# Fp16 split output products of the experts, and new orders in the prologue and first periods

## The chip, the cores and the metric

The kernel is one program on one NeuronCore of a Trainium2 chip. The metric is the device time of one execution in microseconds. The profile names the engines: PE is TensorE (PEld its weight load), DVE is VectorE, ACT is ScalarE, POOL is GpSimd, and SP is SyncE, which issues most DMAs.

## What is computed

Four sequences (batches) of 512 tokens with 128 features pass through four blocks, each with a layernorm ahead and a residual after it. Inputs and outputs are fp32.

```
x = x + cross_attention(norm(x), ctx, ctx, mask)       # 16 heads of 8, 154 keys
x = x + ffn(norm(x))      # ternary weights, 8-bit activations: 128 -> 512, conv of 3 taps, silu, 512 -> 128
x = x + cross_attention2(norm(x), ctx; Wq, Wk, Wv, Wo and biases)
x = x + moe(norm(x))

def moe(x):
    z = project_to_ball(x @ Wp + bp)
    dist = arccosh(1 + 2 * |z - c_e|^2 / ((1 - |z|^2) * (1 - |c_e|^2)))    # 8 centroids
    the 2 nearest experts, softmax(-dist) as weights -> comb
    h = gelu(x @ W1[e] + b1[e])       # 128 -> 512, exact gelu
    y = h @ W2[e] + b2[e]             # 512 -> 128
    return sum over e of comb[e] * y
```

## The kernel before

All batches pass through one software pipeline of periods p = -1 to 3. In period p three batches are at work: batch a = p + 1 in its first attention and the first half of its FFN input, batch b = p in the rest of the FFN and in the second attention, and batch m = p - 1 in its choice of experts. Each engine has its own program (`period` at L866 for ScalarE, L1536 for VectorE, L2015 for TensorE; GpSimd and SyncE have loops over p), written out by hand; engines meet only in semaphores. So what stands next in an engine's list also waits for all that stands ahead of it. There are two halves of a period. In the first, the score pairs of batch a's first attention pass TensorE (score pair, L1846 to L1852), ScalarE (exponential, L830) and TensorE again (weighted values, L1868), while batch b's hidden layer is quantised and its projections made. In the second, VectorE takes the maxima of the second attention of batch b (`maxima`, L1437), twelve per batch, each over 128 x 924 or 128 x 616 token scores (L1894, L1900), and the second attention's score pairs follow. Where TensorE has nothing to do, `keep_busy` (L1640) gives it products whose results nobody reads.

The prologue, before the periods, brings batch 0 to its first maxima: `first_norm(0)` on VectorE (layernorm, then q split into a high and a low fp16 part, L1398 to L1406), `first_keys(0)` on GpSimd (L658: k_blocks, the keys repeated by head with zeros elsewhere, L645, and k_feat, the split features of the keys). Then VectorE writes memsets and sums of the ternary weights (`later_zeros`, L1028, `later_ones`, `sum_bitnet_weights`) and enters period -1.

The MoE is made in two ways. Batches 0 to 2 are sparse: the choices are sorted by expert (`sort_choices`), GpSimd scatters rows by indirect DMA (L627) to fifteen tiles of 128 slots of one expert each, and gathers the outputs back (L638). A slot tile has three steps: `in` (TensorE transposes the tile, ScalarE copies it, L752), `up` (16 fp16 products 128x128 in PSUM with a bias product, L1792 to L1795, then Gelu on ScalarE, L761), `down` (four fp32 products 128x128, L1805; the profile shows each as two instructions, x8). Down steps lag one tile behind the up steps, hidden tiles lie in two buffers. `SLOT_POINTS` (L119) says at which points of which period how many steps are put in: batch 0's slots ride between the second-layer maxima of period 2, those of batch 1 through period 3, and those of batch 2 after period 3. Batch 3 (`DENSE`) is made dense over all eight experts at the end: `hidden_step` (L1689) makes one of the 32 chunks of 128 hidden features (three fp16 products of 512 columns, L1698 to L1700, into one of two banks), Gelu with bias on ScalarE (L741), and `output_step` (L1705 on) one 128-token tile of one expert's output in fp32 (L1712, 8 instructions in the profile). Outputs begin after `LATE` = 3 experts of hidden steps, and a pair of one hidden and one output step alternates from then on. VectorE adds each expert's output times its weight (`expert_adds`, L1347; L1356).

The up products were already three fp16 products: the weight is scaled by 256 and split into ew1_hi and ew1_lo, and the normalised row into rows' high and low part (GpSimd, L614 and L616).

Constants for the centroids and the expert biases (`transpose_centroids`, L1144, `bias_rows`, L1329, `centroid_constants`, L1149) are made in period 0 between the second-layer maxima. The square of z for the distance to the centroids is GpSimd's (`square`, L605; L607), ahead of the residual with bias (x_bo, L685).

## Time and profile before

| | us |
|---|---|
| time, median of three runs | 547.44 (544.98 to 548.59) |
| profiled execution, its own time | 547.33 |
| its span, first to last instruction | 545.2 |
| TensorE busy in the span | 485.9 (89%) |
| VectorE busy | 341.4 (63%) |
| ScalarE busy | 270.5 (50%) |
| GpSimd busy | 100.7 (18%) |

The chain of work that ended last runs over TensorE for 58% of the span, VectorE for 28% and ScalarE for 9%. A busy share is an average over stages with different limits, so each stage is read for itself: where the engine with the longest list has no idle time, its own instructions set the length; where it waits, the last wait to end does. The rows of the timeline carry in brackets the idle time of the engine before the instruction and what released it. "x8" merges instructions of the same line that follow each other. Times of the timeline are from the start of the span.

### The profile page before, as it was taken

How to read it: one execution, taken by the hardware profiler on the slowest of the kernel's cores; microseconds unless marked ns; L12 is line 12 of the kernel's file. 1: busy time of each engine (PE TensorE's matmuls, PEld its weight loads, DVE VectorE, ACT ScalarE, POOL GpSimd, SP SyncE). 2: the span in 40 equal slices, each digit the busy share in tenths (PEclk: the TensorE clock that was granted, in tenths of full speed). 3: DMA queues.
4: the chain of work that ended last, by engine and by line, in shares of the span. 5: the costliest groups of instructions: out<-in, count | busy, mean ns of one | idle time of the engine just before them, and what ended most of it. 6: DMA issues, size and time to landing. Idle time of an engine off the chain costs nothing.

```text
span 545.2 us, 10180 instructions
## 1 busy us (share of the span) xinstructions
PE 485.9 (89%) x3677; PEld 278.7 (51%) x3677; DVE 341.4 (63%) x1088; ACT 270.5 (50%) x468; POOL 100.7 (18%) x111
## 2 busy tenths in 40 slices
PE   6799788997789999899998999799779889999996
PEld 2233333342234534234434888247657539877786
DVE  7894878849668888987987526136994323610232
ACT  1356153771673564574467355746343674454342
POOL 5000320003021010345010500081114140014000
PEclk9899989999899999999999799899968999999899
DMA  6690100002000002003000111210011410011000
GB/s 186 184 295 12 55 2 0 1 1 55 2 1 0 1 1 56 1 10 102 2 2 0 36 45 36 72 35 6 20 45 35 112 54 20 22 37 39 1 20 20
DMA packets 31975, 22.17 MB, mean 41 GB/s; under 512 B 5672, under 2 KB 28472, under 8 KB 31928
## 3 DMA queue, kind: packets, MB, share of 16 engines
q1 hardware_dynamic: 29528, 17.90, 11.6%
q0 software_dynamic: 1536, 3.15, 2.0%
q8 instruction: 32, 0.52, 0.4%
q10 hardware_dynamic: 864, 0.47, 0.3%
q14 instruction: 15, 0.12, 0.1%
HBM read 13.98 MB, written 7.54 MB: 39 GB/s over the span
## 4 chain that ended last, share of the span: by engine, by line
PE 58%; DVE 28%; ACT 9%; issue 3%; DMA 1%; ACTq 0%; DVEq 0%
PE ps L1868 8%; DVE q_feat L1437 7%; PE ps L1805 7%; PE ps L1712 6%; ACT probs L830 3%; PE ps L1644 3%; PE ps L1894 3%; PE ps L1900 2%; PE ps L1792 2%; PE ps L1793 2%; PE ps L1878 2%; PE ps L1795 2%; PE ps L1794 2%; PE ps L1849 2%; PE ps L1852 2%
## 5 line engine op out<-in xcount | busy, mean ns | idle before, releaser
L1437 DVE TENSOR_REDUCE q_feat<-ps 128x6 f16<-128x924 f32 (+1 forms) x96 | 93.6, 1015 | 40.7 <-PE ps L1894 30.4
L830 ACT ACTIVATE probs<-ps 128x1024 f32<-128x1024 f32 x80 | 77.8, 1026 | 18.0 <-PE ps L1852 11.5
L1644 PE MATMUL ps<-ones,ident 128*128 128x512 f16 x206 | 57.4, 399 | 6.1 <-DVE minus_round L1063 4.8
L1805 PE MATMUL ps<-ew,hidden 128*128 x360 | 53.3, 296 | 0.0
L1805 PEld LDWEIGHTS ps<-ew,hidden 128*128 128x128 f32 x360 | 46.7, 204 | 1.8 <-issue 1.0
L1792 PE MATMUL ps<-tile_hot,eb_rows 128*128 128x128 f16 x180 | 40.9, 227 | 3.1 <-ACT slot_t L752 3.1
L1793 PE MATMUL ps<-slot_t,ew_hi 128*128 128x128 f16 x180 | 41.1, 228 | 0.1
L752 ACT ACTIVATE slot_t<-ps 128x256 f16<-128x256 f16 x45 | 17.2, 383 | 48.0 <-PE ps L1779 47.9
L1794 PE MATMUL ps<-slot_t,ew_hi 128*128 128x128 f16 x180 | 40.9, 227 | 0.0
L1795 PE MATMUL ps<-slot_t,ew_lo 128*128 128x128 f16 x180 | 40.9, 227 | 0.0
L820 ACT ACTIVATE q_op<-ps 128x512 f16<-128x512 f16 x32 | 19.0, 593 | 43.2 <-PE ps L1915 43.2
L1894 PE MATMUL ps<-k_blocks,q_hi_t 64*128 64x462 f16 (+1 forms) x192 | 34.0, 352 | 6.8 <-DVE q_feat L1437 5.3
L1712 PEld LDWEIGHTS ps<-ew,probs 128*128 128x128 f32 x256 | 34.0, 197 | 6.1 <-ACT probs L741 2.1
L1868 PE MATMUL ps<-probs,v_main 128*32 128x512 f32 x256 | 36.6, 646 | 0.0
L741 ACT ACTIVATE probs<-ps,eb 128x512 f32<-128x512 f32 x32 | 21.9, 687 | 28.1 <-PE ps L1700 28.1
L1849 PE MATMUL ps<-q_op,k_main 32*128 32x512 f16 x128 | 23.5, 388 | 13.8 <-ACT probs L830 13.8
L1712 PE MATMUL ps<-ew,probs 128*128 128x128 f32 x256 | 34.5, 282 | 1.3 <-DVE y_sum L1356 1.3
L1868 PE MATMUL ps<-probs,v_rest 128*32 128x512 f32 x256 | 35.4, 627 | 0.0
L627 POOL DMA_INDIRECT slots_in<-rows,places x24 | 24.4, 1018 | 50.7 <-DVE tile_e L1290 44.1
L761 ACT ACTIVATE hidden<-ps 128x512 f32<-128x512 f32 x45 | 26.7, 594 | 13.4 <-PE ps L1795 13.4
L638 POOL DMA_INDIRECT y_back<-slots_out,places x24 | 24.6, 1025 | 44.2 <-DMA slots_out<-hidden 37.7
L1644 PEld LDWEIGHTS ps<-ones,ident 128*128 128x128 f16 x206 | 18.6, 101 | 25.7 <-issue 10.8
(307 smaller groups left out, 894.9 us busy)
## 6 DMA issues: line engine op xcount, KB each, us to landing
slot_rows<-slots_in SPq DMA_DIRECT2D x9, 256.0 KB, 3.4
slots_out<-hidden SPq DMA_DIRECT2D x9, 256.0 KB, 2.3
hidden<-moe_w_dram SPq DMA_DIRECT2D x1, 2048.0 KB, 9.2
slots_in<-slot_rows SPq DMA_DIRECT2D x2, 960.0 KB, 8.1
x_in<-x_dram SPq DMA_DIRECT2D x4, 256.0 KB, 2.8
out_dram<-y_sum SPq DMA_DIRECT2D x4, 256.0 KB, 2.2
slot_rows<-slots_in SPq DMA_DIRECT2D x3, 192.0 KB
slots_out<-hidden SPq DMA_DIRECT2D x3, 192.0 KB, 2.1
```

What stands on the lines that cost most here:

```text
L830: nc.scalar.activation(probs[:, slot:slot + 2, :], bank(2 * (k % 2), 2).rearrange("p (c t) -> p c t", c=2), ACT.Exp).then_inc(exped[l].sem, 1)
L1437: nc.vector.tensor_reduce(shift[:, :, h0:h0 + n], scores.rearrange("p s (h k) -> p s h k", k=KEYS), AX_X, ALU.max, negate=True).then_inc(m ...
L1644: nc.tensor.matmul(bank(i), ident16[:], ones16[:].unsqueeze(1).broadcast_to([P, TILES, P]), start=True, stop=True)
L1712: mm = nc.tensor.matmul(bank(6 + e % 2)[:, t * D:(t + 1) * D], dense_hidden[:, e % 2, c, t * P:(t + 1) * P], ew2[:, e, c], start=(c == 0), ...
L1792: nc.tensor.matmul(dst[:, cols], eb1_rows[:, c], hot, start=True, stop=False)
L1793: nc.tensor.matmul(dst[:, cols], w_high, x_high, start=False, stop=False)
L1794: nc.tensor.matmul(dst[:, cols], w_high, x_low, start=False, stop=False)
L1795: mm = nc.tensor.matmul(dst[:, cols], w_low, x_high, start=False, stop=True)
L1805: mm = nc.tensor.matmul(slot_out_bank(m, k)[:, at:at + D], slot_hidden[:, k % 2, c], ew2_flat[:, c * D:][:, bass.ds(first_of[m, k], D)], s ...
L1849: mm = nc.tensor.matmul(dst, k_main[l][rows, g], q_op[rows, g], start=True, stop=(l == 1))
L1868: mm = nc.tensor.matmul(bank(4 + g % 2)[quad, :], values[:, 4 * g + j, :], probs[:, n % RING, :], start=(c == 0), stop=(c == 1), tile_posi ...
L1894: mm = nc.tensor.matmul(bank(2 * (m % 2) + s)[:, 0:n * KEYS], q_hi_t[rows, t * P:(t + 1) * P], k_blocks[l][rows, h0:h0 + n, :].rearrange(" ...
```

## The change

It has six parts.

1. *Fp16 output products.* W2 is scaled by 256 and split into ew2_hi and ew2_lo, as W1 was. It is loaded later (by SyncE, once ew1_lo is made). ScalarE makes the high part and the scaled weights (16 copies of 128x512 between the maxima of period 1), GpSimd makes the low part (eight subtractions, ahead of its first keys of batch 3). The hidden activations are split too: ScalarE computes a Gelu a second time into fp16 for the high part, and a subtraction makes the low part. For slots of batches 0 and 1 VectorE subtracts (`slots_at` is new there), for batch 2 GpSimd does. A down step is 12 fp16 products, lags two tiles behind the up steps, and hidden tiles lie in three buffers. For the dense batch, the hidden banks are four instead of two, `LATE` counts 6 chunks; the high part is ScalarE's for chunks below 8 and the even ones (20 of 32), VectorE's cast for the others (12); the low part is GpSimd's for chunks below 8 and for 23, 27 and 31 (11), VectorE's for 21. Outputs lag three chunks more, the additions of the last expert are per tile with a bank for each.
2. *Prologue.* GpSimd makes the constants that `keep_busy` needs first, and two value operands; its first k_blocks wait for the layernorm instead of running beside it. VectorE's memsets, ones and weight sums go behind the first twelve maxima. `keep_busy` gets 12 instead of 22. Keys of the next batch are loaded earlier, into a second ctx_k, and GpSimd's work on them begins after x1 is out instead of after q's input is quantised.
3. *Period 0.* Bias transposes, centroid transposes and products, and VectorE's constants from them go from the second-layer maxima to the first half, between score pairs. Key operands, values and key features of batch 1 move into period 0.
4. *The square of z* goes from GpSimd to ScalarE.
5. *End of a period p >= 0.* VectorE runs first_norm of the next batch, then low_input and bias_keys_values; TensorE and ScalarE finish the fourth weighted values and copy before the next batch's keys.
6. *Slots of batch 2* start one step earlier, at a new point of period 3, and other counts stand at the points.

The core of the diff:

```diff
@@ SyncE
+            load_keys(1)
...
-            sp.dma_start(ew2[:], moe_w2.rearrange("e (c p) d -> p e c d", p=P)).then_inc(s_exp_rest, 16)
+            load_x(1)
+            sp.wait_ge(s_ew1_lo, 1)
+            sp.dma_start(ew2_raw, moe_w2.rearrange("e (c p) d -> p e c d", p=P)).then_inc(s_exp_w2, 16)
@@ GpSimd
+            nc.gpsimd.memset(ones16[:], 1.0).then_inc(s_sort_pool, 1)
-            pool.wait_ge(s_sort_pool, 2)
-            def square(m):
-                wait(pool, z_out, m, 1)
-                nc.gpsimd.tensor_tensor(z_sq[:], zc[:, :, 0:D], zc[:, :, 0:D], ALU.mult).then_inc(z_squared.sem, 1)
...
                 if b:
+                    wait(pool, kf_t[0], b - 1, 1)
+                    features(b, 0, ctx_k[b % 2][:])
+                    wait(pool, s_tok[0], b - 1, 3 * TILES)
+                    blocks(0, ctx_t[b % 2][:, 0:KEYS])
                     wait(pool, mask_loaded, b, 32)
-                blocks(0, ctx_t[b % 2][:, 0:KEYS])
...
                 else:
+
+                    wait(pool, ln_out[0], b, TILES)
+                    blocks(0, ctx_t[b % 2][:, 0:KEYS])
...
+            def low_output_weights():
+
+                for e in range(EXPERTS):
+                    pool.wait_ge(s_ew2, 2 * (e + 1))
+                    nc.gpsimd.tensor_tensor(ew2_lo[:, e], ew2_raw[:, e], ew2_hi[:, e], ALU.subtract).then_inc(s_ew2_lo, 1)
+
+            def slot_lows(m, tiles):
+
+                for k in tiles:
+                    wait(pool, slot_g, m, 2 * k + 2)
+                    nc.gpsimd.tensor_tensor(slot_g_lo[:, k % 3], slot_hidden[:, k % 3], slot_g_hi[:, k % 3],
+                                            ALU.subtract).then_inc(slot_low[m].sem, 1)
...
-            square(DENSE)
+            slot_lows(DENSE - 1, range(SLOT_TILES))
+            dense_lows(n for n in LOW_ON_POOL if n < 2 * CH)
             gather(DENSE - 1)
+            dense_lows(n for n in LOW_ON_POOL if n >= 2 * CH)
@@ ScalarE
-                    if e >= 2:
-                        wait(act, y_mm, 0, e - 1)
-                    nc.scalar.activation(dense_hidden[:, e % 2, c], hidden_bank(n), ACT.Gelu, bias=eb1[:, n:n + 1],
+                        wait_lows(act, n - 2 * CH)
+                    nc.scalar.activation(dense_hidden[:, at], hidden_bank(n), ACT.Gelu, bias=eb1[:, n:n + 1],
                                          scale=1.0 / W1_SCALE).then_inc(gelu.sem, 1)
+                    if n in HIGH_ON_SCALAR:
+                        if e >= 2:
+                            wait(act, y_mm, 0, TILES * (e - 1))
+                        nc.scalar.activation(dense_hi[:, at], hidden_bank(n), ACT.Gelu, bias=eb1[:, n:n + 1],
+                                             scale=1.0 / W1_SCALE).then_inc(high_act.sem, 1)
...
+                        nc.scalar.activation(slot_hidden[:, k % 3], made, ACT.Gelu,
+                                             scale=1.0 / W1_SCALE).then_inc(slot_g.sem, 1)
+                        if k >= 3:
+                            wait(act, slot_y, m, k - 2)
+                        elif m:
+                            wait(act, slot_y, m - 1, SLOT_TILES)
+                        nc.scalar.activation(slot_g_hi[:, k % 3], made, ACT.Gelu,
+                                             scale=1.0 / W1_SCALE).then_inc(slot_g.sem, 1)
...
+                        if p == 1 and n < EXPERTS:
+                            output_weights(n)
@@ VectorE
             first_norm(0)
-            later_zeros()
-            later_ones()
-            sum_bitnet_weights()
             for p in range(-1, BATCH):
...
+                    sum_bitnet_weights()
+                    later_zeros()
                     make_bitnet_weights()
+                    later_ones()
...
+                if second and not choice:
+                    bias_rows()
+                    transpose_centroids()
+                    centroid_constants()
...
                     if a + 1 < BATCH:
                         first_norm(a + 1)
+                    if p >= 0:
+                        low_input(a)
+                    bias_keys_values(a)
...
-            expert_adds(range(4))
-            slot_adds(DENSE - 1)
-            expert_adds(range(4, EXPERTS))
+            for e in range(2, EXPERTS):
+                dense_halves(e)
+                expert_adds(range(e - 2, e - 1))
+                if e == EXPERTS - 2:
+                    slot_adds(DENSE - 1)
+            expert_adds(range(EXPERTS - 2, EXPERTS))
@@ TensorE
                 for c in range(CH):
+                    g_high, g_low = (g[:, e % 2 * CH + c, t * P:(t + 1) * P] for g in (dense_hi, dense_lo))
+                    nc.tensor.matmul(dst, g_high, ew2_hi[:, e, c], start=(c == 0), stop=False)
+                    nc.tensor.matmul(dst, g_high, ew2_lo[:, e, c], start=False, stop=False)
+                    mm = nc.tensor.matmul(dst, g_low, ew2_hi[:, e, c], start=False, stop=(c == CH - 1))
+                mm.then_inc(y_mm.sem, 1)
...
-            keep_busy(22, 4)
+            keep_busy(12, 4)
...
-            expert_steps(range(CH), range(0))
-            expert_steps(range(CH, late), range(late - CH))
+            expert_steps(range(LATE), range(0))
             weight_transposes(DENSE)
+            expert_steps(range(LATE, 2 * CH), range(1))
             bias_products(DENSE)
-            expert_steps(range(late, CH * EXPERTS), range(late - CH, CH * (EXPERTS - 1)))
-            expert_steps(range(0), range(CH * (EXPERTS - 1), CH * EXPERTS))
+            expert_steps(range(2 * CH, CHUNKS), range(1, TILES * EXPERTS))
```

## Rows read from the trace of the kernel before

**Rows 1.** Stretches: length; PE, weight load, DVE, ACT, POOL busy; clock; DMA share; GB/s

```profile
33.30:53.70 20.40, 19.64 (x131) 6.51 (x129) 13.29 (x40) 13.99 (x16) 0.00 (x0) 1.00 0.41 115
...
210.20:245.90 35.70, 32.10 (x215) 12.35 (x212) 31.71 (x94) 19.73 (x37) 12.00 (x13) 0.95 0.09 26
...
360.40:411.00 50.60, 41.87 (x378) 32.58 (x378) 38.24 (x156) 21.59 (x49) 14.14 (x14) 0.89 0.11 30
...
447.00:484.90 37.90, 35.63 (x425) 33.48 (x424) 17.50 (x88) 18.16 (x39) 1.03 (x1) 1.00 0.11 30
...
sum 545.20, PE 485.92 PEld 278.75 DVE 341.39 ACT 270.51 POOL 100.74; mean PE 28.58 PEld 16.40 DVE 20.08 ACT 15.91 POOL 5.93
```

**Rows 2.** Timeline of VectorE (start us, length us, operation), prologue and border to period 0

```profile
6.08 2.16 DVE L1005 TENSOR_SCALAR rstd<-newton 128x4 int32<-128x4 int32 x1
...
12.76 0.69 DVE L1406 TENSOR_TENSOR q_feat<-q_f,q_hi 128x512 f16<-128x512 f32 x1
...
20.10 3.08 DVE L1437 TENSOR_REDUCE q_feat<-ps 128x6 f16<-128x924 f32 x3
...
57.34 0.17 DVE L1005 TENSOR_SCALAR rstd<-newton 128x4 int32<-128x4 int32 x1
```

**Rows 3.** Timeline of GpSimd, its first key blocks and the square of z:

```profile
5.97 2.24 POOL L645 TENSOR_TENSOR k_blocks<-ctx_t,half_blocks 128x1232 f16<-128x1232 f32 x1 [1.42 <-DMA ctx_k<-ctx_km_dram]
...
191.39 1.04 POOL L607 TENSOR_TENSOR z_sq<-zc 128x512 f32<-128x512 f32 x1 [18.42 <-DVE zc L1172]
```

**Rows 4.** Timeline of VectorE, period 0, period 1 and the end:

```profile
125.23 0.17 DVE L1146 COPY cent_t<-ps 128x8 f32<-128x8 f32 x1 [0.62 <-PE ps L2214]
...
127.33 9.09 DVE L1437 TENSOR_REDUCE q_feat<-ps 128x4 f16<-128x616 f32 x10
138.29 0.17 DVE L1152 TENSOR_SCALAR c_norm<-ps 128x8 f32<-128x8 f32 x1 [1.87 <-PE ps L2227]
...
191.42 1.03 DVE L1005 TENSOR_SCALAR rstd<-newton 128x4 int32<-128x4 int32 x1
...
468.55 0.69 DVE L1193 TENSOR_REDUCE r<-z_sq 128x4 f32<-128x512 f32 x1 [1.15 <-POOL z_sq L607]
...
479.78 0.19 DVE L1253 TENSOR_TENSOR comb<-weighted 128x32 f32<-128x32 f32 x1
...
541.06 1.13 DVE L1356 SCALAR_TENSOR_TENSOR y_sum<-ps,comb,y_sum 128x128 f32<-128x128 f32 x4 [2.60 <-PE ps L1712]
```

**Rows 5.** Timeline of TensorE, period 0, border to the second half:

```profile
146.79 0.73 PE L1650 MATMUL ps<-ident,x_whole 128*128 128x128 f32 x4 [1.77 <-DVE x_whole L1475]
147.45 1.94 PE L1868 MATMUL ps<-probs,v_main 128*32 128x512 f32 x8
...
153.74 1.07 PE L1868 MATMUL ps<-probs,v_main 128*32 128x512 f32 x8
```

**Rows 6.** Groups by line and form: busy us, mean ns, idle before

```profile
L761 ACT ACTIVATE hidden<-ps 128x512 f32<-128x512 f32 x45 | 26.7, 594 | 13.4 <-PE ps L1795 13.4
...
L616 POOL TENSOR_TENSOR rows<-xn,rows 128x512 f16<-128x512 f32 x3 | 3.5, 1150 | 0.3
```

**Rows 7.** Timeline of TensorE, one slot tile and the dense experts:

```profile
456.64 0.22 PE L1792 MATMUL ps<-tile_hot,eb_rows 128*128 128x128 f16 x1
...
457.48 0.22 PE L1795 MATMUL ps<-slot_t,ew_lo 128*128 128x128 f16 x1
...
505.29 1.77 PE L1712 MATMUL ps<-ew,probs 128*128 128x128 f32 x8 [1.34 <-DVE y_sum L1356]
...
510.10 1.05 PE L1712 MATMUL ps<-ew,probs 128*128 128x128 f32 x8
...
511.63 1.05 PE L1712 MATMUL ps<-ew,probs 128*128 128x128 f32 x8
```

**Rows 8.** Timeline of ScalarE, copies of two slot tiles that follow each other:

```profile
477.43 0.38 ACT L752 ACTIVATE slot_t<-ps 128x256 f16<-128x256 f16 x1 [1.13 <-PE ps L1779]
...
479.44 0.38 ACT L752 ACTIVATE slot_t<-ps 128x256 f16<-128x256 f16 x1 [1.14 <-PE ps L1779]
```

356 lines of the change are left out of this document (241 added, 115 removed).

## The prediction

> **What bounds the kernel now.** I read the page first, then the busy time by stretch, then the timelines of each engine at the stage borders, and last the groups of instructions by form. The stretches [rows 1] show TensorE busy for 485.92 of 545.20 us, in every stage but a few the engine whose work follows itself without a gap. The gaps sit where VectorE holds the chain: the first maxima start only at 20.10 us [rows 2], the stretch 210.20 to 245.90 has 3.6 us of TensorE idle, 360.40 to 411.00 has 8.7 us at a mean granted clock of 0.89. In the stretch of pure slots, 447.00 to 484.90, TensorE is busy 35.63 of 37.90 us while VectorE has 17.50 and ScalarE 18.16: there only TensorE's own products set the time. So a saving in matmuls counts nearly in full late, a saving on VectorE counts in the prologue and in the first periods.
>
> All differences below are against the profiled execution, 547.33 us with a span of 545.20 (2.1 us lie around it). The median of the three runs, 547.44, is 0.1 above.
>
> **A. Prologue, -6.3 us.** The first layernorm ends with the low part of q at 12.76 + 0.69 = 13.45 us; the maxima start at 20.10 [rows 2]. The 6.65 us between are memsets and weight sums, which the change puts behind the first twelve maxima or (two value operands) on GpSimd; the scores that the maxima read wait for none of that. The change also makes GpSimd's k_blocks (5.97, 2.24 us) [rows 3] wait for the layernorm: the VectorE step at 6.08, started beside it, took 2.16 us where the same step at 57.34 took 0.17 [rows 2], and I estimate that the steps behind it, beside the rest of GpSimd's key work, lose as much again. So q is ready about 3.5 earlier, k_blocks ends near 11 instead of 8.2, and the maxima can start near 12.3: 7.8 earlier. I take 6.3, as the clock of the early products is not sure and k_feat's constants follow later. Bounds: the moved VectorE work (about 6 us) must fit in 33.30 to 53.70, where VectorE is busy 13.29 of 20.40 [rows 1], 7.1 spare, filled to about 19.4; if GpSimd's early keys of batch 1 slow it, up to 3 us come back. Range -3 to -8. At the border to period 0 the layernorm no longer meets k_blocks, but TensorE now waits for kv before the next keys: -0.6 (-1.5 to +0.5).
>
> **C. Period 0, -5.8 us.** In the second layer VectorE makes constants between maxima: from 124.61 to 127.33 2.7 us, and from 136.42 to 139.09 2.7 us more (1.87 of it idle, waiting for three products) [rows 4]. Both leave this place. Then TensorE waits 1.77 us for x_whole, and its next eight value products take 1.94 where 1.07 is usual, at the lower of the two clocks; the eight behind them are alike [rows 5]: 1.77 + 1.7. Sum 8.9; of the last two I count 1.6 of 3.5, since the key operands now come ahead of them: -7.0. In the first half the same constants (some 3 us of VectorE, seven small products) now lie between score pairs, where ScalarE's exponentials set the pace and most is covered: +1.2. Range -3 to -8.
>
> **D, E, F. Periods 1 to 3, +0.3 us together.** Period 1, first half: the square of z leaves GpSimd. Its 1.04 us at 191.39 met VectorE's step at 191.42, which took 1.03 us instead of 0.17 [rows 2 to 4]; x_bo, behind it on GpSimd, likely met the next. With both some 1.9 us of VectorE come free, of which TensorE waited for little: -0.5. Second half: ScalarE makes the high and the scaled weights, 16 copies of 128x512 at about 0.55, with overlap, (a Gelu of that size takes 0.594 [rows 6]; a bound from below is nothing to the path, from above the whole 9.5), 8.8 us in 35.70 where it is busy 19.73 [rows 1]: beside the path. GpSimd makes eight low parts at 1.15 (its one subtraction of that size [rows 6]), 9.2 us ahead of the next keys; the keys are pushed onto VectorE's Newton steps, which costs 2.3, of which 1.5 shows. Period 2: fifteen slots with 12 fp16 products for 8 fp32 passes (below), but ScalarE's second Gelu: -1.5. Period 3, first half: VectorE is the chain (38.24 of 50.60 us [rows 1]) and gets the low parts of eight slots at 0.69 (its subtraction at 12.76 [rows 2]), 5.5 us, of which 3.7 lie ahead of a wait of TensorE, less the 1.9 of the square: +1.8; then -1.0 in the rest. Sum: -0.5 + 1.5 - 1.5 + 1.8 - 1.0 = +0.3. Range -4 to +7.
>
> **G. Slots and the dense experts, -10.1 us.** A down or output product is 8 fp32 instructions now; at the tail output products and the three of a hidden chunk repeat every 1.53 us (510.10 to 511.63) [rows 7]: 3 x 0.215 = 0.64 and 0.89. Twelve fp16 products need 12 x 0.056 = 0.67: the sixteen of an up product start from 456.64 to 457.48 [rows 7]. Saved: 0.22 per slot and per output step, 32 x 0.22 = 7.0 us in the dense part. In pure slots the cadence is 2.01 us (477.43 to 479.44 on ScalarE [rows 8]). ScalarE's loop per slot becomes copy 0.28, Gelu 0.55, second Gelu 0.59 and about 0.4 of latency to the next: 1.82 us, against TensorE's 2.01 - 0.22 = 1.79. So ScalarE stands level with TensorE and nearly all is kept: some 16 slots in the stretch to 484.90 [rows 1] lose 0.19 each, 3.0. The dense part is 484.90 to 541.06 [rows 1, 4], 56.2 us. Its 32 pairs are 49.1 us; the rest (weights transposed, the bias, the start, a wait of 1.34 at 505.29 [rows 7] and slow products behind it) 7.1. After: 42.1 for the pairs; 1.7 for transposes; at the start ScalarE must do both Gelus of eight chunks, about 1.28 us (twice 0.594 [rows 6] and a bias) where TensorE needs 0.64; five of them are not covered by other products, so +3.0; before the last expert TensorE waits for VectorE, which does the eight slot adds (2.2, as four adds take 1.13 [rows 4]) behind that expert's halves, and for GpSimd's low part 31, +3.5. Sum 50.3, and with the same short start (0.2) 50.5: -5.7. The last adds go tile by tile: 0.35 instead of 1.13 [rows 4], -0.8. Earlier start -0.6. Together -10.1. Range -14 to -5.
>
> *The port between VectorE and GpSimd.* The rows show VectorE's steps with two operands in SBUF, or fast forms, standing still while GpSimd runs [rows 3, 4]. The Trainium skill, "SBUF — State Buffer", section "SBUF: two separate sides", calls this shared pair "an exclusive lock, not a bandwidth split"; the trace agrees, with 2.16 us for a step of 0.17. That speaks against this change, since 15 GpSimd subtractions now run beside the 50 routing steps of the last batch; it is the first rival.
>
> **Sum.** -6.3 - 0.6 - 5.8 + 0.3 - 10.1 = -22.5; 547.33 - 22.5 = 524.8.
>
> **Rivals.** (1) *The routing chain meets GpSimd* (chance 0.15). 15 subtractions of 1.15 us come once per 1.9 us, and VectorE's ~52 routing steps of 0.2 us wait in between: the chain, 11.4 us from 468.55 to 479.97 [rows 4], becomes 21 at worst. It starts near the old 468.5, shifted with all else, and is needed when weights are transposed, now right after six chunks, near 487 - 3. Up to 21 it overruns by 5, with a late comb_t, a clock dip: +5 to +8, about 531. For it: the rows of the square. Against it: only about half of VectorE's steps meet an instruction. By the skill's page named above, this is how it would go.
>
> (2) *ScalarE or VectorE gives the products' gain wholly back* (0.15): slots stay at 2.01 and the dense pair stays near 1.5, since ScalarE's 20 second Gelus and VectorE's 12 casts (0.43) and 21 subtractions alternate with waits. Then G is 0 to -2 and E 0: about 535.
>
> (3) *The prologue's gain returns* (0.15): VectorE's moved 6 us do not fit ahead of the denominator at 53.7, and half of A and C is lost: +6, about 530.
>
> (4) *Better* (0.14): slots get all 0.22, no stall before the last expert, and C in full: -7, about 517.
>
> (5) *The other side* (0.03): ScalarE's second Gelus land on the path. They are 45 x 0.594 + 20 x 0.64 = 39.5 us [rows 6]. All that isn't product work gives -6.3 - 0.6 - 5.8 + 1.8 - 1.4 = -12.3 (the +0.3 above without the slots' -1.5, and G's last two terms); the products save 77 x 0.22 = 16.9. It decides where more than 29.2 of the 39.5, three quarters, stand on the path; if all do, the time is +10.3, 558. Against it: ScalarE is busy 18.16 of 37.90 in the slots and TensorE's next transposes wait for the first Gelu only in part [rows 1].
>
> **How the numbers follow.** The forecast has 0.38; with it, rivals 1 to 3 (530 to 535) and 4 (517) give faster by over 1%, less 0.04 of them that end within 1% where two of 1 to 3 meet; 5 is slower. The range 512 to 536 takes the forecast's own sum of bounds (each part to its better or worse end, not all at once: about 517 to 533) and the rivals 1 to 4; it leaves out 5, and the ends of 2 and 4, some 2 in 10. A difference of about 1%, 5.5 us, is what a measurement of this kernel can tell from no change: faster by more 0.93, within it 0.04, slower by more 0.03.
>
> **What would show it.** Step A: first maxima near 12.5 instead of 20.10, and k_blocks beginning after the normalisation. C: no idle before the layernorm of the second layer in period 0. D: z_sq on ScalarE, VectorE's step beside it 0.17. G: twelve products in about 0.67; slots near 1.82 apart; hidden and output pairs near 1.31 in the middle; a gap of TensorE before the last expert of some 2.4 us. The forecast is wrong if TensorE waits for ScalarE in each slot, if the steps of routing grow to 0.4 us and TensorE waits ahead of the weight transposes, or if the denominator of the first attention comes later than 47.

## The result, and the profile after

| | before | after |
|---|---|---|
| time, median | 548.02 us (544.98 to 549.07) | 541.19 us (540.09 to 542.3) |
| ratio | 1 | 0.9884 (95%: 0.9839 to 0.993) |
| span of the profiled execution | 545.2 | 540.5 |
| mean granted clock | 0.961 | 0.946 |
| TensorE, VectorE, ScalarE, GpSimd busy | 485.9, 341.4, 270.5, 100.7 | 478.3, 372.6, 309.6, 138.9 |

The change gains 1.2%, where 4.1% was forecast (22.5 us), and 541.19 us lies above the forecast's range of 512 to 536; the span is 4.7 us shorter. Cut at the same landmarks (VectorE's reciprocal of each attention's denominator, the first product of the dense experts, the end), the two spans and those of four experiments divide so (us):

| stretch | before | after | forecast change | measured change | e1 | e2 | e4 | e9 |
|---|---|---|---|---|---|---|---|---|
| prologue and first attention of batch 0 | 53.8 | 46.2 | -6.3 | -7.5 | 45.0 | 44.9 | 44.9 | 44.9 |
| to the first attention of batch 1 | 66.7 | 68.8 | +0.6 | +2.2 | 68.6 | 67.8 | 68.5 | 68.7 |
| second half of period 0 | 40.0 | 34.3 | -7.0 | -5.8 | 34.3 | 34.3 | 34.3 | 34.3 |
| period 1 | 85.5 | 86.5 | +1.0 | +1.0 | 86.2 | 83.9 | 84.6 | 83.9 |
| period 2, first half | 49.8 | 49.8 | 0 | 0 | 49.7 | 49.7 | 49.7 | 49.7 |
| period 2, slots of batch 0 | 64.7 | 67.8 | -1.5 | +3.1 | 64.8 | 64.4 | 63.5 | 64.5 |
| period 3 | 88.0 | 95.2 | +0.8 | +7.3 | 94.4 | 90.2 | 93.6 | 85.9 |
| slots of batch 2, to the dense start | 36.8 | 38.5 | -3.6 | +1.7 | 36.5 | 34.2 | 34.5 | 34.5 |
| dense experts to the end | 60.0 | 53.3 | -6.5 | -6.7 | 53.2 | 54.1 | 51.6 | 53.0 |
| span | 545.2 | 540.5 | -22.5 | -4.7 | 532.8 | 523.4 | 525.3 | 519.2 |

Each column is one profiled execution, and the same code does not take the same time in each: the prologue of the changed kernel takes 44.9 to 46.2 us (after, e1, e3, e6), its slots of batch 0 take 66.4 to 68.1 (after, e3, e6), the dense part of the kernel before 60.0 and 58.4 (e11), that of e4 and e9 51.6 and 53.0. So a single entry is good to some 1.5 us, and the profiled execution after (542.3 us) is the longest of its four.

Everything up to period 1, and the dense part in its sum, went about as forecast. 17.8 us are missing, and nearly all of them (16.4) lie in three rows: both stretches of slots and period 3.

The busy time by stretch after (columns as in [rows 1]):

```profile
12.98:46.23 33.25, 32.42 (x208) 12.20 (x207) 29.58 (x73) 18.71 (x30) 8.62 (x10) 0.97 0.53 153
...
388.00:448.70 60.70, 48.46 (x431) 30.13 (x432) 31.26 (x90) 32.49 (x60) 16.20 (x16) 0.78 0.19 55
448.70:480.00 31.30, 28.63 (x388) 24.71 (x385) 20.34 (x60) 20.54 (x46) 13.89 (x12) 1.00 0.07 19
...
sum 540.50, PE 478.28 PEld 263.02 DVE 372.63 ACT 309.63 POOL 138.91; mean PE 26.57 PEld 14.61 DVE 20.70 ACT 17.20 POOL 7.72
```

The clock is 0.78 over the sixty microseconds of period 3 from 388 on, and VectorE is busy 29.58 of 33.25 us in the prologue's second stretch, the first row here. Span times (one less the mean clock) is 21.3 us before and 29.2 after: 7.9 us more of full clock were lost, against 12.6 us that the rest of the kernel gained.

VectorE in the prologue, answering to [rows 2]:

```profile
6.12 0.17 DVE L1136 TENSOR_SCALAR rstd<-newton 128x4 int32<-128x4 int32 x1
...
9.33 2.61 DVE L1563 TENSOR_TENSOR q_feat<-q_f,q_hi 128x512 f16<-128x512 f32 x1
12.98 1.13 DVE L1596 TENSOR_REDUCE q_feat<-ps 128x6 f16<-128x924 f32 x1 [1.04 <-PE ps L2087]
...
46.23 0.56 DVE L1603 RECIPROCAL denom<-ps 128x64 f32<-128x64 f32 x1 [0.41 <-PE ps L2065]
```

The step at 6.12 takes 0.17 us where it took 2.16, the first maximum starts at 12.98 and not at 20.10, and the first denominator comes at 46.23, 0.41 us after VectorE's list was through (45.83). The subtraction at 9.33 now meets k_blocks and takes 2.61 instead of 0.69; it lies beside TensorE's wait for k_blocks.

VectorE's denominators and the kv step of period 0, answering to [rows 4, 5]:

```profile
115.07 0.56 DVE L1603 RECIPROCAL denom<-ps 128x64 f32<-128x64 f32 x1 [1.02 <-PE ps L2065]
...
141.62 0.69 DVE L1585 TENSOR_TENSOR kv<-ps,kv_bias 128x512 f32<-128x512 f32 x1
149.32 0.56 DVE L1603 RECIPROCAL denom<-ps 128x64 f32<-128x64 f32 x1 [7.01 <-PE ps L2065]
```

From 115.07 to 149.32 are 34.25 us; it was 40.02. The wait of 3.12 us for kv's products is gone and 7.01 of idle stand before the denominator: VectorE no longer bounds this half.

A slot of batch 2, TensorE's output products and ScalarE's copies of the slots that follow, answering to [rows 7, 8]:

```profile
470.52 0.22 PE L1992 MATMUL ps<-ew_hi,hidden 128*128 x1
470.64 0.22 PE L1993 MATMUL ps<-ew_lo,hidden 128*128 x1
470.69 0.22 PE L1994 MATMUL ps<-ew_hi,hidden 128*128 x1
470.75 0.22 PE L1992 MATMUL ps<-ew_hi,hidden 128*128 x1
```

```profile
470.34 0.38 ACT L858 ACTIVATE slot_t<-ps 128x256 f16<-128x256 f16 x1 [1.22 <-PE ps L1963]
...
472.63 0.38 ACT L858 ACTIVATE slot_t<-ps 128x256 f16<-128x256 f16 x1 [0.93 <-PE ps L1963]
...
474.89 0.38 ACT L858 ACTIVATE slot_t<-ps 128x256 f16<-128x256 f16 x1 [0.41 <-PE ps L1963]
```

The copies are 2.29 and 2.26 us apart. They were 2.01. The product pairs start 0.055 apart only within a group; the group of three repeats after 0.23 us instead of 3 x 0.056 = 0.17.

The clock in period 3, before and after:

```profile
395.00:404.00 9.00, 6.06 (x54) 5.38 (x54) 8.09 (x48) 4.98 (x15) 0.00 (x0) 0.77 0.21 59
404.00:412.00 8.00, 6.53 (x47) 4.46 (x47) 4.83 (x15) 2.11 (x5) 4.88 (x5) 0.50 0.11 35
412.00:420.00 8.00, 8.00 (x80) 6.99 (x78) 4.42 (x5) 3.09 (x8) 3.11 (x4) 0.91 0.12 36
```

```profile
388.00:397.00 9.00, 4.28 (x51) 3.84 (x52) 8.33 (x43) 3.22 (x9) 0.00 (x0) 0.63 0.06 17
397.00:405.00 8.00, 6.06 (x46) 3.69 (x44) 6.84 (x23) 3.41 (x9) 3.37 (x4) 0.56 0.23 70
405.00:413.00 8.00, 6.56 (x51) 5.23 (x49) 3.73 (x5) 3.28 (x7) 4.62 (x5) 0.65 0.13 46
413.00:422.00 9.00, 9.00 (x100) 7.03 (x97) 4.42 (x6) 3.24 (x8) 0.00 (x0) 0.74 0.01 2
```

Before, the lower level (a granted clock of 0.50 is 1.2 of 2.4 GHz) held for about 14 of these us; after, for some 24. What TensorE did as the clock fell:

```profile
388.67 0.40 PE L2010 MATMUL ps<-ident,q_hi 128*128 128x128 f16 x4 [2.93 <-DVE q_hi L1561]
...
392.17 0.27 PE L1992 MATMUL ps<-ew_hi,hidden 128*128 x1 [2.35 <-DVE hidden L1390]
...
396.59 0.21 PE L1920 MATMUL ps<-chosen_any,before 128*128 128x32 f16 x1 [1.70 <-DVE chosen_any L1371]
```

It stood idle 2.93 us for the high part of the second attention's q, 2.35 us for a slot's low part on VectorE, 1.70 us for the choices.

The tail: TensorE's two waits in the dense part, and VectorE in the routing of the last batch.

```profile
494.27 0.23 PE L1897 MATMUL ps<-ew_hi,probs 128*128 128x128 f16 x1 [1.73 <-POOL probs L772]
...
532.98 0.23 PE L1897 MATMUL ps<-ew_hi,probs 128*128 128x128 f16 x1 [2.40 <-POOL probs L772]
```

```profile
467.51 0.69 DVE L1321 TENSOR_REDUCE r<-z_sq 128x4 f32<-128x512 f32 x1 [0.70 <-ACT z_sq L893]
...
469.23 1.15 DVE L1141 SCALAR_TENSOR_TENSOR r<-r 128x4 f32<-128x4 f32 x1
...
484.56 0.19 DVE L1381 TENSOR_TENSOR comb<-weighted 128x32 f32<-128x32 f32 x1
```

The chain that ran from 468.55 to 479.97 now runs from 467.51 to 484.75: six of its steps of 0.16 to 0.19 us take 1.06 to 1.19, for the seven subtractions of 1.15 us that GpSimd starts in that time. No row of TensorE waits for this chain. It does wait for the layernorm ahead of it, in which two steps of 0.16 us (at 458.15 and 460.27) take 1.09 and 1.01 beside GpSimd's subtractions at 458.08 and 460.08:

```profile
462.48 0.66 PE L1830 MATMUL ps<-ident,xn 128*128 128x128 f32 x4 [1.67 <-DVE xn L1555]
```

The kernel before, e2 and e4, which have no subtractions of GpSimd there, have no such wait.

### The profile page after: what moved, and what is told of

The parts are those of the page before. It is cut to its first block, busy times and chain, and to the rows that moved or that the text cites. A ratio compares the mean times of both kernels' runs of the same rounds, so it can differ in the third digit from the quotient of the medians.

```text
span 540.5 us, 11220 instructions
## 1 busy us (share of the span) xinstructions
PE 478.3 (88%) x3967; PEld 263.0 (49%) x3967; DVE 372.6 (69%) x1145; ACT 309.6 (57%) x553; POOL 138.9 (26%) x148
## 4 chain that ended last, share of the span: by engine, by line
PE 58%; DVE 23%; ACT 12%; issue 4%; POOL 1%; DMA 1%; POOLq 0%; ACTq 0%; DVEq 0%
PE ps L2055 11%; DVE q_feat L1596 7%; ACT probs L952 4%; PE ps L1824 3%; PE ps L2039 3%; PE ps L2065 3%; PE ps L2036 2%; PE ps L1977 2%; PE ps L2081 2%; PE ps L1976 2%; PE ps L1993 2%; PE ps L2087 2%; ACT L898 2%; PE ps L2033 2%; PE ps L1992 2%
## 5 line engine op out<-in xcount | busy, mean ns | idle before, releaser
L1824 PE MATMUL ps<-ones,ident 128*128 128x512 f16 x188 | 53.2, 400 | 5.6 <-DVE minus_round L1191 4.8
L1977 PE MATMUL ps<-slot_t,ew_hi 128*128 128x128 f16 x180 | 42.1, 234 | 0.1
L1978 PE MATMUL ps<-slot_t,ew_hi 128*128 128x128 f16 x180 | 41.3, 229 | 0.0
L1992 PE MATMUL ps<-ew_hi,hidden 128*128 x180 | 37.9, 227 | 3.6 <-DVE hidden L1390 2.3
L683 POOL DMA_INDIRECT slots_in<-rows,places x24 | 24.5, 1022 | 59.4 <-DVE tile_e L1445 52.8
L1390 DVE TENSOR_TENSOR hidden<-hidden 128x512 f16<-128x512 f32 x30 | 20.4, 690 | 26.9 <-ACT hidden L876 26.9
L1993 PE MATMUL ps<-ew_lo,hidden 128*128 x180 | 38.1, 226 | 0.1
L1994 PE MATMUL ps<-ew_hi,hidden 128*128 x180 | 38.1, 227 | 0.0
L2055 PE MATMUL ps<-probs,v_rest 128*32 128x512 f32 x256 | 36.5, 645 | 0.0
L701 POOL TENSOR_TENSOR k_blocks<-k_t,half_blocks 128x1232 f16<-128x1232 f32 x4 | 9.0, 2244 | 102.1 <-DVE kv L1585 102.1
L959 ACT ACTIVATE o_t<-ps 128x512 f32<-128x512 f32 x32 | 19.1, 598 | 26.7 <-PE ps L2055 26.5
```

Of the source, the lines that this page charges most:

```text
L1824: nc.tensor.matmul(bank(i), ident16[:], ones16[:].unsqueeze(1).broadcast_to([P, TILES, P]), start=True, stop=True)
L1977: nc.tensor.matmul(dst[:, cols], w_high, x_high, start=False, stop=False)
L1978: nc.tensor.matmul(dst[:, cols], w_high, x_low, start=False, stop=False)
L1992: nc.tensor.matmul(dst, g_high, w_high, start=(c == 0), stop=False)
L1993: nc.tensor.matmul(dst, g_high, w_low, start=False, stop=False)
L1994: mm = nc.tensor.matmul(dst, g_low, w_high, start=False, stop=(c == CH - 1))
```

## The experiments

All ratios are against the kernel before. e1 to e4, e5 to e8 and e9 to e11 ran together.

**e1: constant weight addresses in the slots.** Two rivals for the slots: TensorE's instruction stream, or ScalarE's loop with the low part behind it.

```diff
-  w_high, w_low = (w[:, c * P:][:, bass.ds(first, P)] for w in ew1_flat)
+  w_high, w_low = (w[:, c * P:(c + 1) * P] for w in ew1_flat)
...
-  w_high, w_low = (w[:, c * D:][:, bass.ds(first_of[m, k], D)] for w in ew2_flat)
+  w_high, w_low = (w[:, c * D:(c + 1) * D] for w in ew2_flat)
```

> The changed kernel, with the weight address of every slot product a constant (expert 0's weights for all slot tiles, so the outputs of the sparse batches are not the reference's). Work, shapes and waits are the same; the register instructions that compute addresses between TensorE's products go. In the changed kernel a pure slot of batch 2 takes 2.26 us (copies at 470.34, 472.63, 474.89, 477.11) although ScalarE is idle 0.9 us and GpSimd 1.1 us in each, and the products start 0.055, 0.055, 0.115 us apart by threes. Theory (TensorE's instruction stream is the bound: fp16 products with computed addresses come slower than it multiplies): slots at 1.80 to 1.90 us, the time about 10 us shorter than the changed kernel, near 531. Rival (the loop over ScalarE's two Gelus and the low part is the bound): slots stay at 2.2 to 2.3, the time at 541.

Measured: 535.81 us (531.32 to 537.09), ratio 0.9782 (0.9717 to 0.9847). TensorE and ScalarE in a slot:

```profile
465.40 0.22 PE L1992 MATMUL ps<-ew_hi,hidden 128*128 128x128 f16 x1
465.45 0.22 PE L1993 MATMUL ps<-ew_lo,hidden 128*128 128x128 f16 x1
465.51 0.22 PE L1994 MATMUL ps<-ew_hi,hidden 128*128 128x128 f16 x1
465.56 0.22 PE L1992 MATMUL ps<-ew_hi,hidden 128*128 128x128 f16 x1
```

```profile
465.43 0.38 ACT L858 ACTIVATE slot_t<-ps 128x256 f16<-128x256 f16 x1 [0.45 <-PE ps L1963]
...
467.25 0.38 ACT L858 ACTIVATE slot_t<-ps 128x256 f16<-128x256 f16 x1 [0.45 <-PE ps L1963]
```

The same products now start every 0.055 us throughout, and the copies are 1.82 us apart. So the 2.26 us are TensorE's instruction stream. In the changed kernel TensorE's list has two register instructions for each three products of an output step (register, product, register, product, product), and in the up step two for each four products. The trace of the changed kernel has them, in the queue of the weight loads (`PEldq`), 180 at each line; that of e1 has none at these lines:

```profile
L1993 PEldq ALU_OP  x180: 32/32/32, 296.9 to 487.0; - x180
```

By their rows the sixteen of a slot (twelve of 32 ns, four of 46) come to 0.57 us, and e1 took 0.44 us out of a slot. The fp32 output step of the kernel before has one such instruction of 37 ns for each product of 0.22 us. That it covers them, and that twelve short products leave no time for theirs, is a reading of these rows and not a separate measurement. The up step, whose code did not change, slows as well: its sixteen products start from 471.20 to 472.20, 1.00 us, where [rows 7] had 0.84. That the register instructions and not some other cost of a computed address are the cause is not separated by this run.

The time came out 5.4 us below the changed kernel, about half of the 10 expected, and with single times from 531.32 to 537.09 us the ratio is not clear of the changed kernel's (0.9839 to 0.993). In the profile the slots of batch 2 shorten by 1.9 us and those of batch 0 by 3.0 (1.6 against e3, whose slots are the changed kernel's). Both together take 101.3 us, against 106.3 after and 101.5 before: with the pace that the forecast had counted on, the slots are level with the kernel before, not 5.1 us faster. One part of the rest is seen: TensorE now waits 3.09 us for the same layernorm (1.67 after), and the clock behind the wait is 0.74 and 0.83 for 8 us. Period 3 stayed long (94.4), so the slots' rate is not its cause.

**e2: the change without its part 1.** One fp32 W2, no second Gelu, no low parts; everything else as in the change.

```diff
-        ew2_hi = sb("ew2_hi", [P, EXPERTS, CH, D], F16)
-        ew2_lo = sb("ew2_lo", [P, EXPERTS, CH, D], F16)
+        ew2 = sb("ew2", [P, EXPERTS, CH, D])
...
-                    nc.tensor.matmul(dst, g_high, ew2_hi[:, e, c], start=(c == 0), stop=False)
-                    nc.tensor.matmul(dst, g_high, ew2_lo[:, e, c], start=False, stop=False)
-                    mm = nc.tensor.matmul(dst, g_low, ew2_hi[:, e, c], start=False, stop=(c == CH - 1))
+                    mm = nc.tensor.matmul(dst, dense_hidden[:, e % 2 * CH + c, t * P:(t + 1) * P], ew2[:, e, c],
+                                          start=(c == 0), stop=(c == CH - 1))
```

> The changed kernel without its part 1: slots' and dense products in fp32 from one fp32 W2, no second Gelu, no low parts, no split weights; all else of the change stays (down steps two behind, four hidden banks, additions per expert). Theory (part 1 gains 7 us in the dense part and loses 3 in the slots of batch 0, about 7 in period 3 and 2 in the slots of batch 2): 541 + 7 - 12 = 536, faster than the changed kernel. Rival, as forecast (part 1 gains some 11): 551, slower than the kernel before.

Measured: 527.19 us (525.38 to 529.57), ratio 0.9652 (0.9601 to 0.9703). Without part 1 the change is 14 us faster than with it, more than the 5 expected. The dense part was the surprise. The hidden products of two chunks that follow each other, with an output step between:

```profile
489.34 0.38 PE L1855 MATMUL ps<-rows,ew_hi 128*128 128x512 f16 x1
...
490.88 0.38 PE L1855 MATMUL ps<-rows,ew_hi 128*128 128x512 f16 x1
```

They are 1.54 us apart, the old pace [rows 7], against 1.32 with fp16. Yet the dense part takes 54.1 us, 5.9 less than before and 0.7 more than with fp16. The 5.9 us are the order's (weight transposes right after six chunks, four banks, additions by tile): no wait of 1.34 us, no products at the lower clock behind it, no additions of 1.13 at the end. The lower clock alone was some 1.6 of them: in e11, which has the dense part of the kernel before, it stayed at 1.00 and the part took 58.4. Fp16 saves 32 x 0.22 = 7 us of products and gives 6.3 back; the rows that show where are ScalarE's two Gelus for each of the first eight chunks, TensorE's waits of 1.73 and 2.40 us, and the clock (0.97 against 1.00). Period 1 is 2.6 us shorter without the splitting of W2, the slots of batch 0 3.4, period 3 5.0, the slots of batch 2 4.3.

**e3: filler products ahead of the waits of period 3.**

```diff
+                    if p == DENSE:
+                        keep_busy(10, 3)
                     q_transposes(b, 1)
+                if p == DENSE:
+                    keep_busy(9, 3)
                 slots_at(p, "key_features")
...
+                    if p == DENSE:
+                        keep_busy(5, 3)
                     rank_choices(m)
```

> The changed kernel with 24 products that nobody reads (5.2 us of TensorE) ahead of three waits of period 3, where TensorE stood idle 2.93, 2.35 and 1.70 us. In the changed kernel the granted clock is 0.63 from 388 to 397, 0.56 to 405, 0.65 to 413 and 0.74 to 422; before it was 0.77 from 395 to 404, 0.50 to 412, 0.91 to 420. Theory (period 3's loss of 7 us is that longer stretch at the lower clock, begun by TensorE's idle time): clock near 1 from 388 on, the stretch 388 to 448.7 some 6 us shorter, time about 535. Rival (the loss is VectorE's longer chain itself): the same 541, or up to 2 more.

Measured: 540.24 us (537.96 to 544.31), ratio 0.9888 (0.9857 to 0.992): no difference to the changed kernel (0.9884) within the intervals. Period 3 took 92.6 us, 2.7 less, in the profiled execution; the clock held at 1.00 to 393 and then fell all the same (0.53 from 396 to 400). Two waits, of 1.33 and 1.61 us, were left. By itself this decides nothing.

**e4: slots in fp32, the dense batch in split fp16.** Both forms of W2 don't fit side by side, so ew2 stays fp32 (scaled by 256), and its parts are made in the tail in buffers that are free by then.

```diff
+        ew2 = sb("ew2", [P, EXPERTS, CH, D])
...
+        ew2_hi = o_t[:].rearrange("p g t -> p (g t)").bitcast(F16).rearrange("p (e c d) -> p e c d", e=EXPERTS, c=CH)
+        ew2_lo = [q_op[:].rearrange("p g t -> p (g t)").rearrange("p (e c d) -> p e c d", e=4, c=CH),
+                  q_feat[:].rearrange("p t h f -> p (t h f)").rearrange("p (e c d) -> p e c d", e=4, c=CH)]
...
+                        if m == DENSE - 1 and 5 <= k < 5 + EXPERTS:
+                            high_output_weights(k - 5)
...
-                            nc.tensor.matmul(dst, g_high, w_high, start=(c == 0), stop=False)
-                            nc.tensor.matmul(dst, g_high, w_low, start=False, stop=False)
-                            mm = nc.tensor.matmul(dst, g_low, w_high, start=False, stop=(c == CH - 1))
+                            mm = nc.tensor.matmul(dst, slot_hidden[:, k % 3, c],
+                                                  ew2_f32[:, c * D:][:, bass.ds(first_of[m, k], D)],
+                                                  start=(c == 0), stop=(c == CH - 1))
```

> The changed kernel with the slots' output products back in fp32 (one Gelu, no low part) and only the dense batch in split fp16; W2 stays fp32 and is split in the tail into buffers that are free by then (8 copies on ScalarE, 8 subtractions on GpSimd). Theory (fp16 pays only where addresses are constant): dense part 53 us as in the changed kernel, slots of batch 2 at 2.0 us, slots of batch 0 31.9 us as before, period 3 near the kernel before (88 us): 541 - 12 = 529. Rival (slots gain by fp16 too, and period 3's loss has another cause): 541 to 545.

Measured: 527.49 us (527.12 to 527.93), ratio 0.9646 (0.9609 to 0.9683). The slots come back (63.5 and 34.5 us) and the dense part is 51.6, 2.5 better than in fp32 (e2). But as a whole e4 is level with e2 (0.9652), and e9, with the same code in the dense part and the same wait of 2.40 us ahead of the last expert, takes 53.0. The clock behind that wait is the difference (e4 first, then e9):

```profile
518.70:523.70 5.00, 2.85 (x48) 2.68 (x48) 2.77 (x10) 0.00 (x0) 0.62 (x1) 1.00 0.04 11
```

```profile
511.20:516.20 5.00, 4.32 (x48) 4.18 (x48) 2.42 (x9) 0.00 (x0) 0.62 (x1) 0.66 0.02 5
```

So fp16 in the dense part is worth 2.5 us where the clock stays up behind the wait, and 0.7 to 1.0 where it falls, as it did after and in e9. Period 3 did not come back: 93.6 us, with no low part of a slot left on VectorE. Its clock:

```profile
388.00:396.00 8.00, 6.06 (x44) 4.13 (x42) 5.23 (x17) 2.61 (x8) 4.26 (x5) 0.50 0.09 28
396.00:404.00 8.00, 7.23 (x41) 5.65 (x40) 2.62 (x3) 2.31 (x5) 3.70 (x4) 0.50 0.12 41
...
420.00:439.20 19.20, 15.75 (x106) 4.96 (x107) 2.20 (x9) 13.77 (x18) 8.21 (x8) 0.82 0.33 98
```

So the low parts on VectorE are not most of what makes period 3 long, and on period 3 the rival was right: its loss has another cause.

**e5: the first k_blocks beside the layernorm again.** The wait for the norm is taken out.

```diff
-                    wait(pool, ln_out[0], b, TILES)
                     blocks(0, ctx_t[b % 2][:, 0:KEYS])
```

> The changed kernel with the first k_blocks of GpSimd starting as soon as the keys are there again, beside the first layernorm. Theory (VectorE stands still while GpSimd's instruction runs): VectorE's step of 0.17 us at 6.12 takes about 2.2 us, q comes 2 to 3.5 us later, the first maxima start at 13 to 14.5 us instead of 12.98, as k_blocks itself is ready 3 us sooner (TensorE waited 1.75 us for it at 11.49); first denominator 45.5 to 47.5 instead of 46.23: the net is within 1.5 us of nothing. Rival (the wait for the norm is what gained in the prologue): the first denominator 3 us or more later.

Measured: 545.35 us (543.63 to 547.6), ratio 0.9977 (0.995 to 1.0003). VectorE:

```profile
5.95 1.72 DVE L1550 TENSOR_SCALAR newton<-mean_var 128x4 f32<-128x4 f32 x1
...
16.07 1.13 DVE L1595 TENSOR_REDUCE q_feat<-ps 128x6 f16<-128x924 f32 x1 [2.37 <-PE ps L2086]
```

A step of 0.17 us takes 1.72, the first maximum starts at 16.07, 3.1 us later than with the wait, and the first denominator at 49.18 instead of 46.23. The rival was right: of the 7.5 us gained in the prologue 3.0 hang on this wait. The whole kernel loses 4.2 us by it (0.9977 against 0.9884).

**e6: low part 31 on VectorE, slot additions last.**

```diff
-LOW_ON_POOL = [n for n in range(CHUNKS) if n < 2 * CH or n >= 5 * CH and n % CH == CH - 1]
+LOW_ON_POOL = [n for n in range(CHUNKS) if n < 2 * CH or n in (23, 27)]
...
                 expert_adds(range(e - 2, e - 1))
-                if e == EXPERTS - 2:
-                    slot_adds(DENSE - 1)
+            slot_adds(DENSE - 1)
             expert_adds(range(EXPERTS - 2, EXPERTS))
```

> The changed kernel with the low part of chunk 31 on VectorE instead of GpSimd and the eight slot additions behind the last expert's halves. In the changed kernel TensorE waits 2.40 us ahead of the last expert's first product. Theory (that wait is the slot additions, 2.37 us, in VectorE's list ahead of the last halves): the wait falls to 0.3 or less, the dense part shortens by 1.5 to 2.2 us, as the additions now stand nearer the end. Rival (ScalarE's Gelus set it): wait still above 1.5 us.

Measured: 541.61 us (539.98 to 542.8), ratio 0.9898 (0.9866 to 0.993).

```profile
533.29 0.22 PE L1896 MATMUL ps<-ew_hi,probs 128*128 128x128 f16 x1 [2.60 <-DVE y_sum L1513]
```

The wait of 2.40 us stayed, at 2.60; its releaser is now an addition of VectorE (the output bank of the last expert but two). The theory was wrong, and the rival fits: VectorE's halves for the last expert stand ahead of the additions that free the bank, and in this run VectorE itself waits 1.47 us for ScalarE within those halves.

**e7: e4 with e6's edit and VectorE's casts for the first eight chunks too.**

```diff
-HIGH_ON_VECTOR = [n for n in range(CHUNKS) if n >= 2 * CH and n % 2]
-LOW_ON_POOL = [n for n in range(CHUNKS) if n < 2 * CH or n >= 5 * CH and n % CH == CH - 1]
+HIGH_ON_VECTOR = [n for n in range(CHUNKS) if n % 2]
+LOW_ON_POOL = [n for n in range(CHUNKS) if n < 2 * CH and n % 2 == 0 or n in (23, 27)]
```

> The kernel of the tail split (slots' output products in fp32, dense in fp16) with e6's edit, and with VectorE's casts for all odd chunks, the first eight among them, whose low parts VectorE makes too, so that ScalarE and GpSimd have four of these eight. In the tail split TensorE waits 1.56 us for the first low parts and 2.39 ahead of the last expert. Theory: both waits go, ScalarE's first eight chunks take 6.9 us instead of 9.1, dense part 51.6 to 48.5, time about 524. Rival (TensorE is bound by the Gelus' rate elsewhere): the same 527.

Measured: 530.78 us (527.83 to 531.97), ratio 0.9704 (0.9655 to 0.9753), where 524 was expected: slower than e4 by the medians, though the intervals overlap. Neither wait went. TensorE's wait for the first low parts grew from 1.56 to 2.39 us, and the dense part took 52.8 instead of 48.5. VectorE:

```profile
480.70 1.34 DVE L1398 CAST probs<-probs 128x512 f16<-128x512 f32 x1
482.14 1.52 DVE L1405 TENSOR_TENSOR probs<-probs 128x512 f16<-128x512 f32 x1
```

The cast of 0.42 takes 1.34 us and the subtraction of 0.69 takes 1.52, beside GpSimd's subtractions at 480.24 and 481.97. The kernel holds several edits at once; these rows say that shared work between the two engines is slow, not how much of the 3.3 us against e4 each edit has.

**e8: e7 with filler, between the score pairs of period 3 too.** To e3's three places comes a fourth.

```diff
+                    if p == DENSE:
+                        keep_busy(10, 3)
                     q_transposes(b, 1)
+                if p == DENSE:
+                    keep_busy(9, 3)
                 slots_at(p, "key_features")
...
+                    if p == DENSE:
+                        keep_busy(5, 3)
                     rank_choices(m)
...
                     for k in range(2, 5):
+                        if p == DENSE:
+                            keep_busy(2, 7)
                         score_pair(b, 1, k)
```

> e7's kernel with products that nobody reads ahead of three waits of period 3 (24 of 512 columns) and between the score pairs of its second attention (6). In the tail split the granted clock was 0.81 from 380 to 388, 0.50 to 404, 0.91 to 412 and 0.82 from 420 to 439, which is 12 us of full clock lost; e3's filler brought the first stretch from 0.57 to 0.87. Theory: period 3 shortens by 3 to 6 us against e7, time about 520. Rival (the filler stands in the way or the clock falls anyway): the same as e7 within 1 us.

Measured: 525.51 us (523.65 to 526.99), ratio 0.9607 (0.9568 to 0.9646), 5.3 us faster than e7. Period 3 after the x of the feed-forward: 69.2 us against 74.8.

**e9: e4 with the same filler** (e8's diff, word for word).

> The tail split (e4) with e8's filler products in period 3. Theory (the clock after TensorE's idle time is what period 3 pays for; e8's filler took it from 74.8 to 69.2 us): period 3 from 74.8 to about 69, time 522 to 524, the fastest so far. Rival (gain by chance of the run): 527.5 as e4.

Measured: 521.07 us (520.13 to 522.93), ratio 0.9529 (0.9502 to 0.9557), the fastest. Period 3 takes 85.9 us, 7.7 less than in e4 and 2.1 less than before:

```profile
388.00:396.00 8.00, 4.46 (x47) 2.94 (x47) 6.33 (x19) 3.84 (x11) 4.04 (x4) 1.00 0.13 41
396.00:404.00 8.00, 8.00 (x91) 6.58 (x91) 3.82 (x5) 2.71 (x6) 3.94 (x4) 1.00 0.13 43
...
412.00:434.00 22.00, 19.11 (x157) 8.23 (x156) 4.77 (x12) 17.18 (x24) 8.23 (x8) 1.00 0.32 91
```

```profile
380.01 0.40 PE L2007 MATMUL ps<-ident,q_hi 128*128 128x128 f16 x4 [0.72 <-DVE q_hi L1557]
...
386.74 0.19 PE L1917 MATMUL ps<-chosen_any,before 128*128 128x32 f16 x1 [0.63 <-DVE chosen_any L1370]
```

The clock is 1.00 in all of these rows, where e4 had 0.50, 0.50 and 0.82. TensorE's waits for q's high part and for the choices fell from 2.88 and 3.60 us to 0.72 and 0.63, filled by the first 24 of the 30 products that nobody reads. The other six come late:

```profile
416.55 0.60 PE L1820 MATMUL ps<-ones,ident 128*128 128x512 f16 x2
```

This is the first pair between the score pairs, and the clock had been 1.00 from 380 to 412 already. So in this kernel the filler ahead of the waits was enough for the stretches that stood at 0.50 in e4; the six can only have to do with what follows (0.82 from 420 on in e4).

**e10: e2 with the same filler** (e8's diff again).

> The all-fp32 kernel (e2) with the same filler. Period 3 took 71.5 us there, with the clock at 0.51 for 8 us and 0.80 in the last 16; theory: 69 us, time 523 to 526, so that the difference to e9 is what fp16 brings in the dense part (51.6 against 54.1). Rival: 527 as e2.

Measured: 523.43 us (520.84 to 525.49), ratio 0.9574 (0.9542 to 0.9605). It gains 3.8 on e2; its period 3 takes 85.7 us where e2's took 90.2, with the clock at 1.00. By the medians it stays 2.4 behind e9, but the intervals (0.9542 to 0.9605 and 0.9502 to 0.9557) touch, and its profiled execution, the fastest of its six, has a span of 518.8 against 519.2. The dense parts differ by 1.0 in the profiles (54.0 and 53.0). So fp16 in the dense part gains little in the whole kernel, 1.0 us by the profiles and 2.4 by the medians, and these runs hardly tell it from nothing.

**e11: the kernel before, with e3's 24 filler products** (e3's diff).

> The kernel before with 24 filler products ahead of the same three waits of period 3 (waits of 1.86 and 1.79 us, clock 0.57 at 396, 0.5 from 404 to 412). Theory: the clock's loss in 395 to 412, 6 us, shrinks to 2 to 4, the time is 2 to 4 us shorter than before, so the low clock there is no work of the change. Rival: no difference, or slower by up to 3 us, as the filler exceeds the waits.

Measured: 546.29 us (545.29 to 551.0), ratio 1.0003 (0.9976 to 1.003). A miss: the clock from 395 to 404 rose from 0.77 to 0.99, but 0.59 stayed from 404 to 412 and a new dip came at 432 to 440 (0.77 to 0.81), where it had been 1.00. Filler ahead of the waits alone bought nothing here, as in e3. e8 to e10 have filler between the score pairs besides, but the rows of e9 show the clock up before it comes; and they have fp32 slots in the new order, which neither e3 nor e11 has. No run puts the 24 alone into one of these kernels, so which of the two makes the difference is not shown.

## Why the prediction was wrong, step by step

**A, prologue: right.** -7.5 against -6.3, inside its range of -3 to -8 in this execution (six other profiles with the same prologue have 44.9 or 45.0 us, 8.8 to 8.9 below the kernel before); the moved work did fit (VectorE ended at 45.83, 0.4 us before the denominator). The part put down to k_blocks' wait is shown by e5 (3.0 us).

**The border to period 0 and the first half of C: under-sized.** +2.2 against +0.6. No run took this apart.

**C, second half of period 0: right,** -5.8 against -7.0. **D: right in its sum, by two errors that cancel:** +1.0 for period 1, but e2 shows that the splitting of W2 costs 2.6 there, more than the 1.5 that were counted, with other gains beside it.

**E and the slots of G: the step that failed first.** "Twelve fp16 products need 12 x 0.056 = 0.67" was read from the rows of an up product [rows 7], which stood beside an fp32 step. In the slots the weights' addresses are computed, and the slot went from 2.01 to 2.26 us instead of 1.82. With constant addresses it is 1.82 (e1). That the number is the forecast's own is partly chance: the forecast had it from ScalarE's loop, and in e1 ScalarE is idle 0.45 us ahead of each copy. The term of 0.19 us gained per slot (0.22 on TensorE) was 0.25 lost, and the slots of batches 0 and 2 cost 4.8 us where 5.1 were to be gained. Constant addresses bring back 4.9 of these 9.9 us, and the two stretches then take 101.3 us; with fp32 products and no low parts they take 98.6 (e2) and 98.0 (e4). So the low parts and the second Gelu cost too: the wait for the layernorm beside GpSimd's subtractions is a part that the rows show, the rest stays open. In the dense part, where addresses are constant, the same products do come every 0.056 us.

**F, period 3: the step that failed by most.** Forecast +0.8, measured +7.3. I counted VectorE's low parts (1.8 us beyond the square), a gain of 1.0 in the rest, and no clock, though [rows 1] had 0.89 there. Cut at the choices' product, the part ahead of it went from 41.4 to 43.1 us, +1.7, as counted; the part behind it from 46.6 to 52.1, +5.5 where -1.0 was forecast. e4 took the low parts away and period 3 stayed long; e9 took most of TensorE's two longest waits away, and period 3 fell by 7.7 us with the clock at 1.00. From the choices' product to the denominator the profiles need 46.6 us (before), 52.1 (after), 49.4 (e2), 52.8 (e4) at a mean clock of 0.89, 0.80, 0.84 and 0.76, which is 5.1, 10.4, 7.9 and 12.7 us of full clock lost. The longer the stretch, the more was lost; less that, 40.1 to 41.7 remain in each. The subtraction overstates it, as waits don't shrink with the clock: e9 needs 45.1 us there at 1.00, with its filler. So the lower clock is shown to cost 4.5 to 7.7 us of period 3 in the kernels with fp32 slots (e2 to e10, e7 to e8, e4 to e9). For the changed kernel itself, where no run kept the clock up, it is the best account and not a shown one. Why the clock stays low longer in one order than in another is not settled: e3 and e11 removed some of the waits and it fell again elsewhere.

**G, dense part: right in size, wrong in its terms.** -6.7 against -6.5, which is luck in good part. The prediction had 7.0 from products, less waits. e2 shows 5.9 of it with fp32 products, from order alone, and some 1.6 of these are a low clock in the profile before that e11's does not have; fp16 added 0.7, and 2.5 in e4. The gap before the last expert was forecast at about 2.4 and measured 2.40, but e6 shows that the slot additions are not what it hangs on.

**The rivals.** The first (the routing chain meets GpSimd) happened in its mechanism, 11.4 us to 17.2, and the routing chain cost nothing, since TensorE still had six chunks ahead of it; the layernorm ahead of it, which the rival did not name, met the same subtractions and let TensorE wait 1.67 us. The Trainium skill ("SBUF — State Buffer", section "SBUF: two separate sides") calls the shared port pair an exclusive lock. These rows and those of e5 and e7 agree: steps of 0.16 to 0.19 us that meet a subtraction of 1.15 take 1.0 to 1.2. It decides the time only where TensorE needs the result at once. The second, products' gain given back, came nearest (535) and was still too short; it named ScalarE and VectorE, and the cause in the slots was TensorE's own list.

The Trainium skill, "TensorE: Matmul & The Clock Gate", section "HAM oscillation — how this bites in real kernels", describes waits between bursts of products after which the engine goes on at the lower clock, and advises an order of the loop that keeps the engine at work. e8, e9 and e10 agree; e3 and e11 show that removing some of the waits need not be enough.
